# Output layer: bias in the value rows and leaky relu on ScalarE; threshold layer: elu without its clamp and constant

### What does this kernel compute?

```python
def gat_layer(x, graph, W, b):
    h = x @ W
    s = jnp.einsum('bnd,bmd->bnm', h, h) * graph
    s = jnp.where(s == 0.0, NEG_INF, s)
    a = jax.nn.softmax(s, axis=2)
    return jnp.einsum('bnm,bmd->bnd', a, h) + b
# second layer: 8 heads, then the output layer
    out = gat_layer(x, graph, W_out, b_out)
    return jax.nn.leaky_relu(out, negative_slope=0.01)
# third layer (threshold)
    h_prime = jnp.einsum('bij,bjc->bic', att, h)
    return jax.nn.elu(h_prime)
# between the layers
    x = _layernorm(x + _L1_gnn_ref(...), axis=-1)
    x = _layernorm(x + _L2_gnn_ref(...), axis=-1)
```

### What was edited?

In the output layer the bias is added by VectorE to the value rows, in a new tile, before they are split into high and low; ScalarE copies the high part from that tile, and VectorE subtracts to get the low part from it. TensorE's first transposes wait for the addition (which has read the PSUM bank that they overwrite), and its first multiplication with the rows waits for the low part. At the end ScalarE applies leaky relu to the turned half, directly from PSUM and before the division; VectorE then multiplies by the reciprocal of the row sum and adds x in one instruction for each of the half's four tiles. ScalarE's square of the first half comes before its leaky relu of the second. In the threshold layer the exponential reads the divided values themselves, without the minimum with 0; VectorE adds x to max(o, 0), and a last instruction adds min(exp(o), 1) to that. The constant -1 is left out there: the layer norm that follows takes away the mean over the features.

```diff
@@ -1116,23 +1116,23 @@
...
-        rows = sb("rows", [128, NT, 2, F], F32R)
+        rows, rows_b = sb("rows", [128, NT, 2, F], F32R), sb("rows_b", [128, NT, F])
...
-        o, leaky = ([sb(f"{n}{i}", [128, 4, F]) for i in range(2)] for n in ("o", "leaky"))
+        leaky = [sb(f"leaky{i}", [128, 4, F]) for i in range(2)]
...
@@ -1187,7 +1187,7 @@
                 if s in (2, 3):
                     rows_of(range(2 * s, 2 * s + 2))
                 if s == 5:
-                    pe.wait_ge(rows_done, 1)
+                    pe.wait_ge(rows_wide, 1)
                 for n in blocks(s) + [BLOCKS, BLOCKS + 1, BLOCKS + 2] * (s == SLOTS + 5):
                     if n < BLOCKS:
                         if n % 8 == 0:
@@ -1199,6 +1199,8 @@
                     v = n - 3
                     if 0 <= v:
                         c, j = v // 8, v % 8
+                        if v == 0:
+                            pe.wait_ge(rows_done, 1)
                         if c == 1 and j == 0:
                             pe.wait_ge(s_taken, SLOTS)
                         pe.wait_ge(pt_lo, v + 1)
@@ -1216,14 +1218,18 @@
                 act.wait_ge(av_done, 8 * c + 8)
                 act.activation(att[c][:, :], O_ps[c], ACT.Copy).then_inc(att_done, 1)
 
+            def leak(c):
+                act.wait_ge(f_turned, c + 1)
+                act.activation(leaky[c][:, :, :], F_ps[c], ACT.Prelu, alpha=LEAK).then_inc(leaky_done, 1)
+
             ch = HALVES[1]
             act.activation(hi_lo[0:64, ch], h_ps[:, ch], ACT.Copy).then_inc(hi_done, 1)
             act.wait_ge(hi_done, 1)
             act.activation(lo_hi[64:128, ch], hi_lo[0:64, ch].bitcast(F32), ACT.Copy).then_inc(moved, 1)
             for s in STEPS:
                 if s == 4:
-                    act.wait_ge(rows_f, 3)
-                    act.activation(rows[:, :, 0, :], rows_ps, ACT.Copy).then_inc(rows_hi, 1)
+                    act.wait_ge(rows_wide, 1)
+                    act.activation(rows[:, :, 0, :], rows_b[:, :, :], ACT.Copy).then_inc(rows_hi, 1)
                 for n in blocks(s):
                     act.wait_ge(turned, n + 1)
                     wait(act, av_done, n - 3)
@@ -1234,9 +1240,11 @@
                                    accum_out=den[s // 4][:, s % 4:s % 4 + 1]).then_inc(exp_done, 1)
                 if s == SLOTS + 2:
                     take(0)
+            leak(0)
             take(1)
-            for q in range(2):
-                norm.squares(act, q)
+            norm.squares(act, 0)
+            leak(1)
+            norm.squares(act, 1)
 
         @block.gpsimd
         def _(pool):
@@ -1249,26 +1257,25 @@
         def _(dve):
             def divide(c):
 
-                dve.wait_ge(f_turned, c + 1)
+                dve.wait_ge(leaky_done, c + 1)
                 dve.wait_ge(r_ready, c + 1)
                 for q in range(4):
-                    last = dve.scalar_tensor_tensor(out=o[c][:, q, :], in0=F_ps[c][:, q, :], scalar=rden[c][:, q:q + 1], in1=k.b_out[:, :],
-                                                    op0=ALU.mult, op1=ALU.add)
-                last.then_inc(o_done, 1)
-                dve.wait_ge(o_done, c + 1)
-                dve.scalar_tensor_tensor(out=leaky[c][:, :, :], in0=o[c][:, :, :], scalar=LEAK, in1=o[c][:, :, :], op0=ALU.mult,
-                                         op1=ALU.max).then_inc(leaky_done, 1)
-                dve.wait_ge(leaky_done, c + 1)
-                dve.tensor_tensor(norm.x[c], norm.x[c], leaky[c][:, :, :], ALU.add).then_inc(x_done, 1)
+                    last = dve.scalar_tensor_tensor(out=norm.x[c][:, q, :], in0=leaky[c][:, q, :], scalar=rden[c][:, q:q + 1],
+                                                    in1=norm.x[c][:, q, :], op0=ALU.mult, op1=ALU.add)
+                last.then_inc(x_done, 1)
 
             ch = HALVES[1]
             dve.wait_ge(hi_done, 1)
             dve.tensor_tensor(hi_lo[64:128, ch], h_ps[:, ch], hi_lo[0:64, ch].bitcast(F32), ALU.subtract)
             dve.tensor_tensor(lo_hi[0:64, ch], h_ps[:, ch], hi_lo[0:64, ch].bitcast(F32), ALU.subtract).then_inc(lo_done, 1)
             for s in STEPS:
+                if s == 4:
+                    dve.wait_ge(rows_f, 3)
+                    dve.tensor_tensor(rows_b[:, :, :], rows_ps, k.b_out[:, :].unsqueeze(1).broadcast_to([128, NT, F]),
+                                      ALU.add).then_inc(rows_wide, 1)
                 if s == 5:
                     dve.wait_ge(rows_hi, 1)
-                    dve.tensor_tensor(rows[:, :, 1, :], rows_ps, rows[:, :, 0, :].bitcast(F32), ALU.subtract).then_inc(rows_done, 1)
+                    dve.tensor_tensor(rows[:, :, 1, :], rows_b[:, :, :], rows[:, :, 0, :].bitcast(F32), ALU.subtract).then_inc(rows_done, 1)
                 if s < SLOTS:
                     wait(dve, exp_done, s - 2)
                     dve.wait_ge(s_filled, s + 1)
@@ -1316,17 +1323,17 @@
         att = [sb(f"att{i}", [F + 1, 512]) for i in range(2)]
         o = [sb(f"o{i}", [128, 4, F + 1]) for i in range(2)]
         rden = [sb(f"rden{i}", [128, 4]) for i in range(2)]
-        low, elow, joined = (sb(n, [128, 2, 4, F]) for n in ("low", "elow", "joined"))
...
@@ -1427,8 +1434,8 @@
                 act.activation(att[c][:, :], O_ps[:, HALVES[c]], ACT.Copy).then_inc(att_done, 1)
 
             def elu(c):
-                act.wait_ge(low_done, c + 1)
-                act.activation(elow[:, c, :, :], low[:, c, :, :], ACT.Exp).then_inc(elow_done, 1)
+                act.wait_ge(o_done, c + 1)
+                act.activation(elow[:, c, :, :], o[c][:, :, 0:F], ACT.Exp).then_inc(elow_done, 1)
 
             for j in range(6):
                 uplift(j)
@@ -1484,16 +1491,15 @@
                 dve.wait_ge(r_done, c + 1)
                 dve.tensor_tensor(o[c][:, :, 0:F], o[c][:, :, 0:F], rden[c][:, :].unsqueeze(2).broadcast_to([128, 4, F]),
                                   ALU.mult).then_inc(o_done, 1)
+
+            def finish(c):
+
                 dve.wait_ge(o_done, c + 1)
-                dve.tensor_scalar(low[:, c, :, :], o[c][:, :, 0:F], 0.0, None, ALU.min).then_inc(low_done, 1)
-
-            def finish(c):
-
-                dve.wait_ge(elow_done, c + 1)
-                dve.scalar_tensor_tensor(out=joined[:, c, :, :], in0=o[c][:, :, 0:F], scalar=0.0, in1=elow[:, c, :, :], op0=ALU.max,
+                dve.scalar_tensor_tensor(out=joined[:, c, :, :], in0=o[c][:, :, 0:F], scalar=0.0, in1=norm.x[c], op0=ALU.max,
                                          op1=ALU.add).then_inc(join_done, 1)
                 dve.wait_ge(join_done, c + 1)
-                dve.scalar_tensor_tensor(out=norm.x[c], in0=joined[:, c, :, :], scalar=-1.0, in1=norm.x[c], op0=ALU.add,
+                dve.wait_ge(elow_done, c + 1)
+                dve.scalar_tensor_tensor(out=norm.x[c], in0=elow[:, c, :, :], scalar=1.0, in1=joined[:, c, :, :], op0=ALU.min,
                                          op1=ALU.add).then_inc(x_done, 1)
 
             scores(k.a2_b, 0, s2, s2_product, s2_done)
```

More of the change, by code:

```diff
@@ L1131, in output_layer @@
         F_ps = [S_ps[c][:, 0:4 * F].rearrange("p (q f) -> p q f", q=4) for c in range(2)]
[L1132 to L1135, removed]
+        (hi_done, lo_done, moved, rows_f, rows_wide, rows_hi, rows_done, s_filled, s_taken, exp_done, turned, pt_hi, pt_lo,
+         av_done, r_ready, att_done, f_turned, leaky_done, x_done) = (sem(n) for n in (
+            "hi_done", "lo_done", "moved", "rows_f", "rows_wide", "rows_hi", "rows_done", "s_filled", "s_taken", "exp_done", "turned", "pt_hi",
+            "pt_lo", "av_done", "r_ready", "att_done", "f_turned", "leaky_done", "x_done"))
         norm = LayerNorm(nc, k, sb, sem, x_done)
@@ L1318, in threshold @@
         rden = [sb(f"rden{i}", [128, 4]) for i in range(2)]
-        low, elow, joined = (sb(n, [128, 2, 4, F]) for n in ("low", "elow", "joined"))
+        elow, joined = (sb(n, [128, 2, 4, F]) for n in ("elow", "joined"))
         s1_ps, s2_ps, less_ps, sums = pb("s1_ps", [128, N]), pb("s2_ps", [128, N]), pb("less_ps", [128, N]), pb("sums", [128, N])
@@ L1325, in threshold @@
          less_wide, up_done, t_pool, t_vector, e_done, av_done, lone_done, sums_f, means_done, att_done, f_turned, f_done,
-         r_done, o_done, low_done, elow_done, join_done, x_done) = (sem(n) for n in (
+         r_done, o_done, elow_done, join_done, x_done) = (sem(n) for n in (
             "ones_set", "copied", "folded", "ident_set", "s2_product", "s2_done", "s1_product", "s1_done", "s2_f", "z_f", "maxed", "z_done", "top_done",
             "less_done", "less_f", "less_wide", "up_done", "t_pool", "t_vector", "e_done", "av_done", "lone_done",
-            "sums_f", "means_done", "att_done", "f_turned", "f_done", "r_done", "o_done", "low_done", "elow_done", "join_done", "x_done"))
+            "sums_f", "means_done", "att_done", "f_turned", "f_done", "r_done", "o_done", "elow_done", "join_done", "x_done"))
         norm = LayerNorm(nc, k, sb, sem, x_done)
```

### What does the profiler show before the change?

The page is one execution under the profiler, slowest core; times in us unless marked ns, Lnnn a source line. Parts: engine busy times, 40 slices in busy tenths (PEclk is TensorE's granted clock), DMA queues, the critical chain, the costliest instruction groups (busy, mean ns, idle before and its releaser), DMA issues. The chain is left out here.

```text
span 464.7 us, 6457 instructions; the slowest of 8 cores (462.4 to 464.7 us)
## 1 busy us (share of the span) xinstructions
PE 413.2 (89%) x2229; PEld 317.6 (68%) x2229; DVE 362.9 (78%) x586; ACT 325.8 (70%) x507; POOL 213.6 (46%) x179
## 2 busy tenths in 40 slices
PE   6969889989979999999999999999998977893993
PEld 5536577768856878878787878888756755631772
DVE  7868789998768989899998989899756877636312
ACT  4597888999448878787887878888846841872221
POOL 3679898996124234444344444344407004462001
PEclk9979999999779999999999999999999995997898
DMA  4996400000000122221120122212000000000001
GB/s 102 258 215 122 87 1 1 0 1 0 2 0 0 25 24 23 25 23 25 23 24 11 14 23 24 23 24 24 2 0 1 1 0 2 0 1 1 0 0 24
DMA packets 13955, 13.43 MB, mean 29 GB/s; under 512 B 8482, under 2 KB 9698, under 8 KB 13922
## 3 DMA queue, kind: packets, MB, share of 16 engines
q1 hardware_dynamic: 11618, 6.72, 10.4%
q0 software_dynamic: 2304, 6.29, 6.0%
HBM read 14.82 MB, written 0.29 MB: 33 GB/s over the span
## 5 line engine op out<-in xcount | busy, mean ns | idle before, releaser
L1087 DVE TENSOR_TENSOR heads_PTl<-heads_T_ps,heads_PTh 128x512 fp32r<-128x512 f32 x128 | 83.4, 684 | 10.1 <-ACT heads_PTh L982 10.1
L1082 DVE CUSTOM_DVE_ANT_0 heads_neg<-layer_S_ps,program_mask 128x1024 f32<-128x1024 f32 x64 | 77.6, 1216 | 9.9 <-PE layer_S_ps L884 9.1
L982 ACT ACTIVATE heads_PTh<-heads_T_ps 128x512 fp32r<-128x512 f32 x128 | 69.2, 589 | 22.0 <-PE heads_T_ps L896 21.7
L991 ACT ACTIVATE heads_P<-heads_neg,heads_nmax 128x1024 f32<-128x1024 f32 x64 | 74.0, 1157 | 12.9 <-DVE heads_nmax L1082 10.5
L270 POOL TENSOR_TENSOR first_y<-first_y,first_e 128x1024 f32<-128x1024 f32 x31 | 73.4, 2392 | 3.8 <-ACT first_e L546 3.3
L884 PE MATMUL layer_S_ps<-heads_x_cols,heads_y_st 128*128 128x512 f32 x256 | 70.7, 399 | 3.2 <-DVE heads_y_st L1045 2.5
L896 PE MATMUL heads_T_ps<-program_ident,heads_P 128*128 128x128 f32 x512 | 68.4, 274 | 1.9 <-DVE heads_PTl L1087 1.9
L896 PEld LDWEIGHTS heads_T_ps<-program_ident,heads_P 128*128 128x128 f32 x512 | 59.4, 141 | 12.9 <-DVE heads_PTl L1087 4.9
L884 PEld LDWEIGHTS layer_S_ps<-heads_x_cols,heads_y_st 128*128 128x128 f32 x256 | 47.1, 188 | 18.5 <-DVE heads_y_st L1045 5.6
L907 PE MATMUL heads_O_ps<-heads_PTh,heads_x_rows 128*128 128x512 f32 x128 | 56.6, 442 | 0.0
L907 PE MATMUL heads_O_ps<-heads_PTl,heads_x_rows 128*128 128x512 f32 x128 | 50.6, 395 | 0.0
(11 more groups left out here) (388 smaller groups left out, 779.7 us busy)
## 6 DMA issues: line engine op xcount, KB each, us to landing
program_adjT<-in_adjT_dram POOLq DMA_DIRECT2D x8, 512.0 KB, 10.3
heads_rB<-row_dram SPq DMA_DIRECT2D x14, 256.0 KB, 6.1
program_mask<-in_adj_dram POOLq DMA_DIRECT2D x8, 256.0 KB, 19.3
program_wT<-in_WhT_dram SPq DMA_DIRECT2D x2, 256.0 KB
program_w_twice<-in_L_gnn_Wh_dram SPq DMA_DIRECT2D x2, 256.0 KB
program_x<-in_x_dram SPq DMA_DIRECT2D x1, 256.0 KB, 3.6
first_y<-in_HT_dram SPq DMA_DIRECT2D x1, 256.0 KB, 5.7
first_y<-in_xT_dram SPq DMA_DIRECT2D x1, 256.0 KB, 6.7
```

Source lines behind the costliest of these rows:

```text
L982: act.activation(PTh[n % 4][:, :], t_bank(t_item(n // 8, n % 8))[:, :], ACT.Copy).then_inc(pt_hi, 1)
L991: act.activation(P[c % 2][:, i % 4, :], neg[i % 2][:, :], ACT.Exp, bias=nmax[:, i % 2, :], scale=-1.0, accum_out=den[c % 2][:, i % 4:i % 4 ...
L1082: dve.tensor_tensor_reduce(neg[i % 2][:, :], S_ps[r % 2][:, :], k.mask[:, i, :], -1.0, 3.0e38, ALU.add, ALU.min, nmax[:, i % 2, :]).then_i ...
L1087: dve.tensor_tensor(PTl[n % 4][:, :], t_bank(t_item(n // 8, n % 8))[:, :], PTh[n % 4][:, :].bitcast(F32), ALU.subtract).then_inc(pt_lo, 1)
```

### How fast was the old version?

| | |
|---|---|
| time, median of 3 runs | 467.3 us (466.63 to 468.2) |
| the profiled execution's own time | 466.42 us |
| span of its slowest core (8 cores: 462.4 to 464.7) | 464.7 us |
| TensorE matmul busy | 413.2 us (89%) |
| VectorE busy | 362.9 us (78%) |
| ScalarE busy | 325.8 us (70%) |
| GpSimd busy | 213.6 us (46%) |
| output layer's tail, 379.6 to 386.6 us: busy | VectorE 5.16, ScalarE 0.91, GpSimd 2.14, TensorE 1.10 us |
| threshold layer's tail, 420.7 to 428.0 us: busy | VectorE 4.56, ScalarE 1.25, GpSimd 2.04, TensorE 0.00 us |

### Faster or slower?

New time over old: 0.9964, so close to no change.

The changed kernel takes 465.06 us (median of 9 executions) beside 466.74 us for the kernel before in the same session: ratio 0.9964, 95% interval 0.9953 to 0.9975, so 1.7 us less (1.2 to 2.2). The profiled execution took 464.98 us, its slowest core 463.3 us. Single executions of 493 to 499 us, in which the cores of one die showed a lower clock, are left out of all times here. VectorE is busy for 362.1 us (362.9 before), ScalarE for 326.2 (325.8), the matrix products for 413.8 (413.2).

The account below looks back on a forecast made before the run. Three stretches were taken to bound the kernel: the entry to the output layer's block loop and the two normalization tails. 467.3 + 0.13 - 0.42 - 0.96 = 466.05 us, predicted as 466.0, range 464.7 to 467.4.

Parts of the forecast that it names:

- The entry: Entry to the output layer's block loop: VectorE's added 0.69 us pass meets 0.59 us idle, slipping the chain about 0.13 us.
- the earlier transposes: Output layer's entry: TensorE may transpose a microsecond earlier, but ScalarE's copy waits for its exponential; given nothing.
- The output tail: Output layer's second half: ScalarE's leaky relu and four scaled additions, about 1.35 us for 1.78, save 0.42 us.
- No table load: Output layer's tail: ScalarE's leaky relu there was expected to add no table load to the trace's one.
- The threshold tail: Threshold layer's tail: clamp gone, join beside the exponential; 0.58 us saved in first half, 0.38 in second, together about 0.96.
- The clock: Last layer: new tail timing may delay TensorE's clock rise two groups, costing about 3 us, 469 us; slower had 0.10.

Follow-up runs that it names:

- the first three experiments: Output layer's part alone (ratio 0.9987 to the kernel before), threshold layer's part alone (0.9976), and the whole change with TensorE's early transposes taken back (one execution, trace only).

### Why was the prediction right in the total, and which terms were off?

The kernel became faster because three chains of short steps became shorter, each where it stands: 0.27 us at the entry of the output layer, 0.49 us in that layer's tail, 1.03 us in the threshold layer's tail, 1.78 us in all, the same on every core. That these are the cause, and add up, is shown by the two halves of the change run alone: the output layer's part takes 0.75 us from the stages and 0.6 us from the time, the threshold layer's part 1.03 us and 1.1 us; with the whole change the time fell by 1.7 us (466.74 to 465.06). Within the threshold layer, the clamp taken out and the join put beside the exponential were not run apart. The forecast was 1.25 us: 0.13 lost at the entry, 0.42 saved in the output tail, 0.96 in the threshold tail, with the clock left out of the sum.

- **The entry, forecast as 0.13 us lost, was a gain of 0.27 (0.24 up to ScalarE's first copy of a turned block, 0.03 in the block loop behind it). This is the step that failed.** The prediction gave the added bias pass a slip of VectorE, as the pass takes 0.69 us and the idle time was 0.59. But two passes that do not depend on each other follow each other faster than their durations: the pass started as the last one ended, and the next began 0.66 us later, where it would have begun anyway (6.26 us into the stage, before 6.28). And it gave the earlier transposes nothing, since ScalarE's copy came after its exponential. Before, that copy began at 361.05, a little after the exponential's last record ended at 360.92, with no idle time printed; with the transposes early it begins 0.10 us before that record ends. So the copy had been waiting for TensorE after all, by 0.24 us. With TensorE's wait for the low part of the value rows alone put back, the entry took 8.95 us again in place of 8.68, and the loop 18.03 in place of 18.00.
- **The output tail, forecast as 0.42 us saved, gave 0.49.** The reading was right: one step of ScalarE and four scaled additions in place of three dependent steps of VectorE, 1.29 us where they took 1.78 and 1.35 was forecast (1.78 less 1.35 is 0.43). The leaky relu from PSUM took 0.38 us, not 0.42.
- **No table load, as forecast.** The trace after still holds a single one, of 1283 ns, 0.8 us into the span, as before. The Trainium skill, "ScalarE: Activation LUTs", section "What ACT_TABLE_LOAD costs", gives about 1283 ns for such a load; the trace agrees.
- **The threshold tail, forecast as 0.96 us saved, gave 1.03.** In the first half 0.68 in place of 0.58: the square of the layer norm was bound by the copy ahead of it on ScalarE, as forecast, but starts 0.10 us before the copy's record ends. In the second half 0.35 in place of 0.38.
- **The clock, named as the way to end slower, worked against the change but did not turn it.** TensorE has no work in the threshold tail, and its granted clock falls to 0.50 there. Shortening the tail by 1.03 us puts the last layer earlier into that stretch. On two cores, one of each kernel, whose clock fell at the same point (5.62 us after the first step on the threshold layer's first half once turned), half-clock work grew from 4.87 to 5.90 us and the layer from 32.13 to 32.64 us. With TensorE kept busy in the tail by products that nobody reads the layer takes 30.60 us with the change and 30.61 without it, so the clock is the whole of that difference. The slowdown of 3 us that was feared needed a rise later by two groups of eight products (3.41 us each at half clock); the rise kept its time after the fall, so it came 1.03 us later in the layer, and the loss was half a microsecond on a core, half of what the tail had saved. In the time of the kernel, of its slowest core, that is not clear of noise: 1.7 us (1.2 to 2.2) were measured of 1.78. Of the two parts of the profiled executions whose length differs between cores, the core with most took 39.09 us before (6.54 at the start of the threshold layer and 32.55 in the last) and 38.88 after (6.06 and 32.82), although the middle of the cores went up. On the average core it does show: the spans of all cores average 463.71 us in 24 executions of the kernel before, from other sessions, and 462.29 us in the 9 of the changed kernel, 1.42 us less, while with TensorE kept busy in the tail they average 462.00 and 460.08 us (4 executions each), 1.92 us less. So the clock took back some 0.4 to 0.5 us of the change, a term that the sum put at nothing. With the threshold part alone one core's clock rose earlier, 6.8 us after its fall in place of 10.2, and its last layer took 31.40 us. There the average span fell by 1.00 us (to 462.71, 8 executions), nearly all of the 1.03 that the stages gave. That cores such as this one make up for the others is argued from one trace; how often each case occurs was not counted, and why the whole change does not get as much back stays open.

So the forecast total of 1.25 us stood 0.4 us short of the 1.7 measured. That the miss stayed so small is in part luck: the entry was off by 0.40 us and the two tails by 0.07 each, all too low, and the clock that the sum left out took some of that back. The forecast time, 466.05 us, was 1.0 us above the 465.06 measured; 0.6 of that is the starting time, which was 467.3 us in the 3 executions at hand and 466.74 in the 9 of the comparison. The time lies within the forecast range of 464.7 to 467.4 us, near its low end; the change counts as faster by over 0.3% (0.36%), which was given a chance of 0.43, a little behind no change.

### What carries over to other kernels?

In a tail of short dependent steps, count what lies between two hand-offs: moving a step to an idle engine, or beside another, pays in full when the next step waits for it and nothing else. An idle time that a trace does not print is not always zero; compare where an instruction starts with where the engine's last one ended, and whether independent ones overlap there. Before a stage that begins on TensorE, a tail in which TensorE idles may return part of what is saved in it, until TensorE is given something to do: here 29 products that nobody reads took about 2 us off the kernel before (466.5 to 464.47, ratio 0.9960), about as much as the change itself.

### What did the runs show of the hardware?

- The last layer's time followed the clock closely. Over the 40 core records of the five runs without held clock (before, after, and the first three experiments) it grew by 0.47 us for each microsecond between the layer's start and the clock's rise, found by a straight line through 31.36 to 32.84 us. With the clock held at 1.00 it took 30.60 us.
- The granted clock read 0.50 or 1.00 in every stretch cut at its changes (0.98 and 0.99 where a stretch runs past the next fall). The Trainium skill, "TensorE: Matmul & The Clock Gate", section "What's actually happening", says of the ratio that "K is binary"; the stretches shown here agree.
- The rise came 10.2 us after the fall in the threshold tail on every core of the kernel before and after, but 6.8 us after it on two cores of other runs, where the last layer began soonest after the fall (3.59 us with the threshold part alone, 3.67 us with the early transposes taken back).
- The extra products in the tail cost the other engines nothing that shows: the changed kernel's threshold tail took 3.85 and 2.47 us with and without them.
